# x in contiguous pieces, its first load on ScalarE's queue, coefficients and b0 as one load

## What was changed

The host lays x out so that the 128 x 512 elements of each load lie one behind the other in memory; the bytes of a partition in one load stay 2 KB. The first x load is asked for by ScalarE instead of SyncE. Coefficients and b0 come as one array `cols`. The slot numbers and b1 are asked for by ScalarE after its first block of weights. ScalarE makes the high part of the first x ahead of its wait for the coefficients, and VectorE adds the first half block of mask and weights before the low part of the first x.

```diff
--- before.py
+++ after.py
@@ -15,23 +15,23 @@
 SCALING = 2.0
 
 
-def cond_residual_two_layers(nc, x, coeff, slot_ids, mask, w0, b0, w1, b1, lora_a, lora_b, out):
-
-
-
-    NB, _, KT, T = x.shape
+def cond_residual_two_layers(nc, x, cols, slot_ids, mask, w0, w1, b1, lora_a, lora_b, out):
+
+
+
+
+    NB, XG, _, PAIR, T = x.shape
+    KT = XG * PAIR
     D = KT * P
     SLOTS, _, _, R = lora_a.shape
     ST = T // P
-    PAIR = BANK // T
-    XG = KT // PAIR
     NG = 3
     EDGES = (0, 352, 696, R + D)
     LR = 4 * R
     KS = LR + 2
     HALF = D // 2
     HT = KT // 2
-    assert PAIR == 2 and ST == 2 and XG == 4 and LR == 64 and KT == 2 * RING and NB > 2
+    assert PAIR * T == BANK and PAIR == 2 and ST == 2 and XG == 4 and LR == 64 and KT == 2 * RING and NB > 2
 
     with ExitStack() as ctx:
         def sb(name, shape, dt):
@@ -42,11 +42,11 @@
 
 
         ident = sb("ident", [P, P], F32)
-        coeff_all = sb("coeff_all", [P, NB], F32)
+        cols_all = sb("cols_all", [P, NB + KT], F32)
+        coeff_all, b0_cols = cols_all[:, 0:NB], cols_all[:, NB:NB + KT]
         coeff_two = sb("coeff_two", [P, NB], F32)
         coeff_neg = sb("coeff_neg", [P, NB], F32)
         ids = sb("ids", [1, NB], I32)
-        b0_cols = sb("b0_cols", [P, KT], F32)
         w0_t = sb("w0_t", [P, KT, D], F32)
         w1_hi = sb("w1_hi", [P, KT, R + D], F32R)
 
@@ -76,8 +76,7 @@
         t_ps = ctx.enter_context(nc.psum_tensor("t_ps", [P, BANK], F32))
 
 
-        coeff_in = sem("coeff_in")
-        b0_in = sem("b0_in")
+        cols_in = sem("cols_in")
         ids_in = sem("ids_in")
         b1_in = sem("b1_in")
         w0_first = sem("w0_first")
@@ -182,7 +181,7 @@
             def load_x(b, g):
                 need(sp, x_lo_done, XG * (b - 1) + g + 1)
                 sp.dma_start(x_raw[:, PAIR * g:PAIR * (g + 1), :],
-                             x[b, :, PAIR * g:PAIR * (g + 1), :]).then_inc(x_in[g], 16)
+                             x[b, g]).then_inc(x_in[g], 16)
 
             def load_lora(b):
                 slot = sp.value_load(ids[0:1, b:b + 1], min_val=0, max_val=SLOTS - 1)
@@ -191,7 +190,6 @@
                 need(sp, lora_lo_done, 2 * b)
                 sp.dma_start(b_raw[:], lora_b[bass.ds(slot, 1)].rearrange("a r o -> (a r) o")).then_inc(b_in, 16)
 
-            load_x(0, 0)
             sp.dma_start(w0_t[:, 0, 0:HALF], w0[0, :, 0:HALF]).then_inc(w0_first, 16)
             sp.dma_start(ring[:, 0, 0:HALF], mask_v[0, 0][:, 0:HALF]).then_inc(mask_first, 16)
             sp.dma_start(w0_t[:, 0, HALF:D], w0[0, :, HALF:D]).then_inc(w0_in[0], 16)
@@ -224,9 +222,9 @@
             pool.affine_select(ident[:], ident[:], compare_op=ALU.not_equal, fill=1.0, base=0,
                                pattern=[[-1, P]], channel_multiplier=1).then_inc(ident_done, 1)
             pool.wait_ge(ident_done, 1)
-            pool.wait_ge(coeff_in, 16)
-            pool.tensor_scalar(coeff_two[:], coeff_all[:], 2.0, None, ALU.mult).then_inc(coeff_done, 1)
-            pool.tensor_scalar(coeff_neg[:], coeff_all[:], -1.0, None, ALU.mult).then_inc(coeff_done, 1)
+            pool.wait_ge(cols_in, 16)
+            pool.tensor_scalar(coeff_two[:], coeff_all, 2.0, None, ALU.mult).then_inc(coeff_done, 1)
+            pool.tensor_scalar(coeff_neg[:], coeff_all, -1.0, None, ALU.mult).then_inc(coeff_done, 1)
 
             for k in range(KT):
                 pool.wait_ge(w0_first if k == 0 else w0_in[k], 16)
@@ -480,24 +478,25 @@
                 need(act, z_full, NG * ST * b)
                 act.activation(b_stack[0:LR, :], b_raw[:], ACT.Copy).then_inc(lora_hi_done, 1)
 
-            act.dma_start(coeff_all[:], coeff).then_inc(coeff_in, 16)
-            act.dma_start(ids[:], slot_ids).then_inc(ids_in, 16)
-            act.dma_start(b0_cols[:], b0).then_inc(b0_in, 16)
-            act.dma_start(b1_raw[:], b1).then_inc(b1_in, 16)
+            act.dma_start(cols_all[:], cols).then_inc(cols_in, 16)
+            act.dma_start(x_raw[:, 0:PAIR, :], x[0, 0]).then_inc(x_in[0], 16)
             act.wait_ge(ones_done, 1)
             act.activation(h_rows[:, 0, 0:2], h_rows[:, 0, LR:KS].bitcast(F32), ACT.Identity).then_inc(table_used, 1)
             act.wait_ge(table_used, 1)
+            x_high(0, 0)
             act.wait_ge(coeff_done, 2)
 
 
-            x_high(0, 0)
             for k in range(KT):
                 if k % PAIR == 1 and k < KT - 1:
                     x_high(0, k // PAIR + 1)
                 weights_high(0, k)
+                if k == 0:
+                    act.dma_start(ids[:], slot_ids).then_inc(ids_in, 16)
+                    act.dma_start(b1_raw[:], b1).then_inc(b1_in, 16)
             w1_high(0)
             lora_a_high(0)
-            act.wait_ge(b0_in, 16)
+            act.wait_ge(cols_in, 16)
             for g in range(XG):
                 y_high(0, g)
                 w1_high(g + 1)
@@ -626,8 +625,8 @@
             dve.wait_ge(coeff_done, 2)
 
 
+            weights_sum(0, 0, 0)
             x_low(0, 0)
-            weights_sum(0, 0, 0)
             weights_sum(0, 0, 1)
             weights_low(0, 0, 0)
             weights_low(0, 0, 1)
@@ -638,7 +637,7 @@
                 if k % PAIR == 0 and k < KT - PAIR:
                     x_low(0, k // PAIR + 1)
             w1_low(0)
-            dve.wait_ge(b0_in, 16)
+            dve.wait_ge(cols_in, 16)
             y_low(0, 0)
             w1_low(1)
             y_low(0, 1)
@@ -692,11 +691,11 @@
     x, w0, w1, la = (np.asarray(a) for a in (x, L0_cond_W, L1_cond_W, L1_cond_lora_As))
     NB, T, D = x.shape
     KT = D // P
-    given = {"x": x.reshape(NB, T, KT, P).transpose(0, 3, 2, 1),
-             "coeff": np.broadcast_to(np.asarray(condB_coeff), (P, NB)),
+    given = {"x": x.reshape(NB, T, KT // 2, 2, P).transpose(0, 2, 4, 3, 1),
+             "cols": np.concatenate([np.broadcast_to(np.asarray(condB_coeff), (P, NB)),
+                                     np.asarray(L0_cond_b).reshape(KT, P).T], axis=1),
              "slot_ids": np.asarray(itok_B_0_23).reshape(1, NB), "mask": mask_Bx4096x4096_ik1,
-             "w0": w0.T.reshape(KT, P, D), "b0": np.asarray(L0_cond_b).reshape(KT, P).T,
-             "w1": w1.T.reshape(KT, P, D), "b1": np.asarray(L1_cond_b).reshape(KT, P),
+             "w0": w0.T.reshape(KT, P, D), "w1": w1.T.reshape(KT, P, D), "b1": np.asarray(L1_cond_b).reshape(KT, P),
              "lora_a": la.reshape(la.shape[0], KT, P, la.shape[2]).transpose(0, 2, 1, 3), "lora_b": np.tile(np.asarray(L1_cond_lora_Bs), (1, 4, 1))}
     arrays, args = {}, []
     for name, a in given.items():
```

## The computation

```python
def _L0_cond_ref(hidden_states, W, b, coeff, mask):
    output = jnp.einsum('bsi,oi->bso', hidden_states, W) + b
    sign = (2 * mask - 1).astype(hidden_states.dtype)
    diff = jnp.einsum('bsi,bio->bso', hidden_states, sign)
    return output + diff * coeff[:, None, None]

def _L1_cond_ref(x, adapter_mapping, W, b, lora_As, lora_Bs):
    SCALING = 32 / 16
    base_out = jnp.einsum('bti,oi->bto', x, W) + b
    A = lora_As[adapter_mapping]
    Bm = lora_Bs[adapter_mapping]
    lora_h = jnp.einsum('bti,bir->btr', x, A)
    lora_out = jnp.einsum('btr,bro->bto', lora_h, Bm)
    return base_out + lora_out * SCALING

x = x + _L0_cond_ref(x, L0_cond_W, L0_cond_b, condB_coeff, mask)
x = x + _L1_cond_ref(x, slots, L1_cond_W, L1_cond_b, L1_cond_lora_As, L1_cond_lora_Bs)
```

## Baseline

| | |
|---|---|
| time, median of 3 runs | 397.46 us (397.42 to 397.48) |
| time of the profiled execution | 397.17 us |
| its span | 395.3 us |
| TensorE matmul busy | 383.6 us (97%) |
| VectorE busy | 221.3 us (56%) |
| ScalarE busy | 160.0 us (40%) |
| GpSimd busy | 42.4 us (11%) |
| moved by DMA | 61.80 MB, mean 156 GB/s |

### Profiler output for the unedited kernel

One profiled execution on the slowest core, in us unless ns is written; L12 is line 12 of the kernel. 1 busy time (PEld: TensorE's weight loads), 2 busy tenths in 40 slices (PEclk: granted clock), 3 DMA queues, 4 the chain that ended last, 5 costly groups with the idle time before them and its releaser, 6 DMA issues.

```text
span 395.3 us, 6758 instructions
## 1 busy us (share of the span) xinstructions
PE 383.6 (97%) x2782; PEld 381.5 (96%) x2782; DVE 221.3 (56%) x267; ACT 160.0 (40%) x283; POOL 42.4 (11%) x44
## 2 busy tenths in 40 slices
PE   5799999999999999999999999999999999999997
PEld 5698999999999999999999999999999999999996
DVE  2797989658461775617754477525846168471200
ACT  2445946265240643325432552416524064332311
POOL 1235620011000200002000020000200020000200
PEclk9999999999999999999999999999999999999999
DMA  7999926913662166512665026641366315300111
GB/s 236 401 388 312 387 55 234 334 72 110 212 205 95 55 187 202 176 56 80 213 201 179 2 99 202 218 155 44 102 211 206 112 53 169 126 2 2 54 55 53
DMA packets 21056, 61.80 MB, mean 156 GB/s; under 512 B 2698, under 2 KB 3874, under 8 KB 21026
## 3 DMA queue, kind: packets, MB, share of 16 engines
q1 hardware_dynamic: 18208, 52.96, 40.1%
q10 hardware_dynamic: 2754, 8.40, 5.9%
q0 software_dynamic: 64, 0.01, 0.0%
HBM read 52.97 MB, written 8.39 MB: 155 GB/s over the span
## 4 chain that ended last, share of the span: by engine, by line
PE 93%; DMA 2%; SPq 1%; DVE 1%; issue 1%; POOL 0%; ACT 0%; DVEq 0%; ACTq 0%
PE z_ps L322 45%; PE y_ps L298 29%; PE y_ps L308 15%; DMA w_t<-in_w 2%; PE y_ps L322 2%; PE z_ps L366 2%; DVE wc_lo L590 1%; PE t_ps L357 0%; POOL w_t L234 0%; DVE ring L581 0%; SPq L174 0%; SPq L180 0%; SPq L184 0%; ACT y_two L445 0%; DVE y_two L613 0%
## 5 line engine op out<-in xcount | busy, mean ns | idle before, releaser
L322 PE MATMUL z_ps<-w_hi,y_two 128*128 128x344 f32 (+1 forms) x736 | 183.7, 323 | 1.0 <-DVE y_two L613 1.0
L298 PE MATMUL y_ps<-x_two,wc_hi 128*128 128x256 f32 x1024 | 133.5, 283 | 4.8 <-ACT wc_hi L427 4.8
L298 PEld LDWEIGHTS y_ps<-x_two,wc_hi 128*128 128x128 f32 x1024 | 127.7, 192 | 5.2 <-issue 3.4
L322 PEld LDWEIGHTS z_ps<-w_hi,y_two 128*128 128x128 f32 x736 | 129.4, 188 | 1.8 <-issue 1.1
L322 PE MATMUL z_ps<-w_lo,y_two 128*128 128x344 f32 (+1 forms) x368 | 118.2, 321 | 0.0
L590 DVE SCALAR_TENSOR_TENSOR wc_lo<-ring,coeff_neg,wc_hi 128x1024 fp32r<-128x1024 f32 (+1 forms) x65 | 82.6, 1270 | 41.4 <-ACT wc_hi L427 40.6
L427 ACT ACTIVATE wc_hi<-ring,coeff_neg 128x1024 fp32r<-128x1024 f32 (+1 forms) x65 | 74.0, 1138 | 60.3 <-PE y_ps L308 43.3
L581 DVE SCALAR_TENSOR_TENSOR ring<-ring,coeff_two,w_t 128x1024 f32<-128x1024 int32 (+1 forms) x65 | 85.2, 1318 | 2.7 <-DMA ring<-in_mask 1.8
L308 PE MATMUL y_ps<-x_two,wc_lo 128*128 128x256 f32 x512 | 72.1, 283 | 1.5 <-DVE wc_lo L590 1.5
L322 PEld LDWEIGHTS z_ps<-w_lo,y_two 128*128 128x128 f32 x368 | 69.3, 188 | 0.0
L308 PEld LDWEIGHTS y_ps<-x_two,wc_lo 128*128 128x128 f32 x512 | 65.9, 192 | 1.9 <-DVE wc_lo L590 1.9
(11 more groups left out here) (35 smaller groups left out, 98.7 us busy)
## 6 DMA issues: line engine op xcount, KB each, us to landing
ring<-in_mask SPq DMA_DIRECT2D x63, 512.0 KB, 3.5
x_raw<-in_x SPq DMA_DIRECT2D x32, 256.0 KB, 5.2
out<-z_rows ACTq DMA_DIRECT2D x15, 512.0 KB, 2.9
w_raw<-in_w SPq DMA_DIRECT2D x8, 512.0 KB, 11.2
w_t<-in_w SPq DMA_DIRECT2D x7, 512.0 KB, 8.7
b_raw<-in_lora_b SPq DMA_DIRECT2D x8, 256.0 KB, 3.4
w_t<-in_w SPq DMA_DIRECT2D x2, 256.0 KB, 6.1
ring<-in_mask SPq DMA_DIRECT2D x2, 256.0 KB, 6.3
```

The source lines that it names most:

```text
L298: pe.matmul(ys, w, x_two[:, k, n, :], start=(k == 0 and o % PAIR == 0 and n == 0), stop=False, skip_group_check=True)
L322: ins = pe.matmul(z_bank(b, s, g)[:, 0:EDGES[g + 1] - EDGES[g]], ys[:, k, s * P:(s + 1) * P], w[:, k, EDGES[g]:EDGES[g + 1]], start=(k == ...
```

## On the chip

Run time stayed within half a per cent, down by 0.48%.

| | before | after |
|---|---|---|
| time, median | 397.44 us (6 runs, 397.13 to 398.24) | 395.57 us (6 runs, 395.45 to 395.95) |
| time of the profiled execution | 397.17 us | 395.45 us |
| its span | 395.3 us | 393.6 us |
| TensorE matmul busy | 383.6 us (97%) | 385.2 us (98%) |
| moved by DMA | 61.80 MB | 61.80 MB |

The ratio of the times is 0.9952, 95% interval 0.9941 to 0.9963: 1.87 us faster, clear of 0.2%.

What follows compares the result with a forecast made beforehand. TensorE was taken as the limit for nearly the whole span, waiting only at the start for transfers. Terms of 0.45, 0.2, 0.1 and 0 us summed to 0.75 us gained: 396.7 us, range 395.9 to 397.6.

Steps and rivals of the forecast that it cites:

- The start is what counts: First sequence: TensorE waits only there, for masks and weights; the change gains only what it pulls the transfers forward.
- 0.45 us because SyncE no longer asks for x first: Kernel start: SyncE asks for weights at 0.73 instead of 1.18, giving 0.45 us back for everything behind.
- 0.2 us more because x on a second queue fills room in the slow early stretch: Early transfers: 256 KB of x partly fill spare room; a third of their 0.67 us taken, 0.2 us.
- 0.1 us together for contiguous x and the small loads: First sequence's loads: one small load less, two later, and contiguous x; about 0.1 us together, a guess.
- In the same 0.1 us, the small loads: Kernel start: one small load less and two later, counted with contiguous x in about 0.1 us.
- VectorE's new order brings nothing: First sequence: block 0 starts earlier, but block 1 waits for transfers anyway; 0 us.
- In later sequences the layout brings nothing: After the first sequence: TensorE is busy all the time, so x's layout brings nothing.
- The way to a slower kernel: Kernel start: x shares engines with first weights and mask, lands later, delays copies; 398.0 us, slower given 0.10.

## Review

### Why the prediction was wrong

The change gained 1.87 us (397.44 to 395.57, ratio 0.9952); forecast were 0.75 us, 396.7, with a range down to 395.9 that did not hold the result. The main cause is the contiguous layout of x, and in it the first load. In the kernel before, that load reads pieces 8 KB apart; it landed 4.8 us after it was asked for, and the transfer engines moved 125 GB/s from 2 to 4 us. With the new layout alone it landed after 2.9 us, they moved 284 GB/s there, and the kernel took 395.83 us instead of 397.37, 1.54 us less. With everything but the layout the gain was 0.75 us (396.62).

- *The start is what counts: TensorE waits only for the first sequence's transfers, and only what pulls those forward gains.* Right. The stream came 2.24 us earlier at the fourth block's weights (14.26 instead of 16.50), and TensorE was busy without a gap from 60 to 380 us in both kernels. One reading was loose: what began at 24.15 in the kernel before is TensorE's work with the low part of that block; its high part began at 21.74.
- *0.45 us because SyncE no longer asks for x first.* Right in size by the trace: with x put back in front of SyncE's requests alone, the fourth block's weights came 0.44 us later, and the kernel lost 0.44 us, which is inside the noise of two gains.
- *0.2 us more because x on a second queue fills room in the slow early stretch.* Not borne out. The same run took both effects away, and its trace lost no more than the requests' delay. The stretch from 2 to 4 us had a low rate at a busy share of 0.62 of the transfer engines, and this was read as idle capacity. With the layout of x alone changed, the same requests in the same order moved 284 GB/s there: the slow load itself was the cause.
- *0.1 us together for contiguous x and the small loads, "since bytes and pieces per partition stay".* This is the step that failed. The layout was worth 1.12 us on top of the rest (1.87 less 0.75) and 1.54 us alone. The size of the pieces did stay at 2 KB; their distance decided. With the pieces 9 KB apart, as scattered as before, the kernel gained 1.21 us. That the gain without the layout, 0.75 us, equals the whole forecast is luck: the 0.2 us of the second queue did not show, and the small loads brought more than their part of 0.1 us.
- *In the same 0.1 us, the small loads.* Too small as well, by the trace: with slots, b0 and b1 asked for early again, and b0 a load of its own, the weights of the second to fourth block came 0.87 us later, and the kernel lost 0.43 us.
- *VectorE's new order brings nothing, as the second block waits for transfers anyway.* The second block did wait 1.53 us after the change (1.59 before). The order was not tried by itself; the three parts measured on the changed kernel (1.12, 0.44 and 0.43 us) sum to 1.99 us, more than the 1.87 us of the whole, so nothing points to a gain of it, and nothing excludes a few tenths either.
- *In later sequences the layout brings nothing.* Right for the time, as TensorE is busy throughout. The transfers themselves are faster there: the 24 loads of x from 60 to 380 us landed 5.1 to 5.3 us after they were asked for (medians of three kernels with rows 8 KB apart) and after 4.3 to 4.6 us in the five others.
- *The way to a slower kernel: x lands later than now beside the first weights, and the weight copies and the low parts follow it.* Its first half came true: x landed at 5.8 us (asked for at 1.18, landed 4.6 us later) instead of about 5.5. But the coefficients were used at 3.77 us, not 5.93, and ScalarE, which had waited for them, started on x at 5.85 instead of 6.47.

Not all of the lead arrived: 2.25 us at the low part of the fourth block in TensorE's work, 1.66 us at layer 1. The rest was lost in the sixth to eighth block, where the transfer engines are fully busy in both kernels; that these transfers are the reason is argued and not shown.

What stays open is why pieces 8 KB apart are slow, and why in the first sequence the second load of x sometimes costs time and sometimes not. From the second to the third block, between which it lands, 3.26 us pass in the changed kernel and 3.27 us with its x in the old layout, 3.53 us in the kernel before, and 4.12 us with only the first load contiguous. The last is one trace of a kernel whose runs spread from 395.88 to 398.12 us and which gained 0.66 us.

### What to carry to other kernels

Before calling a low rate in the first microseconds start-up time, look at which load is in flight and how long it takes to land: a rate of 125 GB/s at a busy share of 0.62 was one load with pieces of 2 KB lying 8 KB apart, and what stood beside and behind it waited. Lay out contiguously what is loaded first, or try a padded row; equal piece sizes and bytes do not make two layouts equal. Where the start is bound by transfers, loads of a few bytes that nobody needs yet may be worth asking for later; here it was 0.43 us, which the times alone do not settle.

### What the runs showed of the hardware

- A 256 KB load of 128 pieces of 2 KB, 8 KB apart, as the first of the kernel landed 4.8 us after it was asked for, and the engines moved 125 GB/s from 2 to 4 us; contiguous, 2.9 us and 284 GB/s; 9 KB apart, 2.9 us and 297 GB/s.
- Later loads of the same form were slower to land too. For 24 of them, from 60 to 380 us, the medians were 5.1, 5.2 and 5.3 us in three kernels, against 4.3 to 4.6 us in four kernels with contiguous x and 4.4 us with pieces 9 KB apart.
- In the changed kernel the slots and b1 asked for in the first 3 us instead of after the first block, and b0 as a load of its own beside the coefficients (32 B, 4 KB in 8 pieces, 4 KB in pieces of 32 B), held the weights of the second to fourth block back by 0.87 us; the kernel took 0.43 us more.
